# Expert weights kept in SBUF and copied by ScalarE into a ring, in place of a fetch for each block

## What was changed

All eight first-layer matrices are loaded once into `w1_all`, by four transfers that SyncE issues in the last slots of the attention stage. The ring of eight fetched matrices becomes a ring of four in `kb[0]`, which is free by then. ScalarE, at the end of each of its slots, reads the expert of block b + 3 into a register and copies that matrix and bias from `w1_all` into the ring. TensorE waits for that copy in place of a transfer. SyncE fetches rows alone, ScalarE issues no fetches in the expert stage.

```diff
+LATE = 16 * (E // 2) * 3
+W1 = KC * D + KC
+W1_RING = 4
...
-        w1_sb = [sb(f"w1_{i}", [P, KC * D + KC]) for i in range(RING)]
+        w1_all = sb("w1_all", [P, E, W1])
+        w1_sb = [kb[0][:].rearrange("p t f -> p (t f)")[:, W1 * i:W1 * (i + 1)] for i in range(W1_RING)]
...
-        def fetch_w1(eng, b, q):
-
-            ex = eng.value_load(tab[0:1, 1, bass.ds(b, 1)], min_val=0, max_val=E - 1)
-            wait(eng, gelu_done, b - RING + 1)
-            eng.dma_start(w1_sb[q][:], w1b[bass.ds(ex, 1)].rearrange("a p f -> p (a f)")).then_inc(w1_in[q], 16)
...
+            def late_w1(e):
+                sp.dma_start(w1_all[:, bass.ds(e, 2), :], w1b.rearrange("e p f -> p e f")[:, bass.ds(e, 2)]).then_inc(late_in, 16)
...
             for k in range(E + 2, pairs - 2):
+                late_w1(2 * (k - E - 2))
                 slot(k, k % 2)
...
-                if not act_fetches(b, q):
-                    fetch_w1(sp, b, q)
...
-                pe.wait_ge(w1_in[q], 16 * (turn + 1))
+                pe.wait_ge(w1_done, b + 1)
...
-                                         lhsT=w1_sb[q][:, kc * D + ic * P:kc * D + (ic + 1) * P],
+                                         lhsT=w1_sb[q % W1_RING][:, kc * D + ic * P:kc * D + (ic + 1) * P],
...
-                ahead = 3
-                if not known and q == (EARLY - ahead) % RING:
+                if not known and q == RING - W1_RING + 1:
                     act.wait_ge(tab_done, 2)
-                if (not known or b + ahead < blocks) and act_fetches(b + ahead, (q + ahead) % RING):
-                    fetch_w1(act, b + ahead, (q + ahead) % RING)
+                if not known or b + 3 < blocks:
+                    copy_w1(b + 3, q + 3)
+
+            def copy_w1(b, q):
+                ex = act.value_load(tab[0:1, 1, bass.ds(b, 1)], min_val=0, max_val=E - 1)
+                wait(act, gelu_done, b - W1_RING + 1)
+                act.copy(w1_sb[q % W1_RING], w1_all[:, bass.ds(ex, 1), :].rearrange("p a f -> p (a f)")).then_inc(w1_done, 1)
...
                 copy_xbt(0, 0)
+                act.wait_ge(tab_done, 1)
+                act.wait_ge(late_in, LATE)
+                copy_w1(0, 0)
                 copy_xbt(1, 1)
+                copy_w1(1, 1)
                 gelu(0, 0)
                 copy_ot(n + 1)
                 copy_xbt(2, 0)
+                copy_w1(2, 2)
...
-            act.wait_ge(tab_done, 1)
+            copy_w1(3, 3)
```

More of the change, by code:

```diff
@@ L242, in flamingo_block @@
         xb_in = [sem(f"xb_in{i}") for i in range(RING)]
-        w1_in = [sem(f"w1_in{i}") for i in range(RING)]
+        w1_done = sem("w1_done")
         xbn_done, xbt_done, xbt_out = sem("xbn_done"), sem("xbt_done"), sem("xbt_out")
@@ L322, in spread_v @@
                 eng.dma_start(vb[i][H * t:H * t + H, 4 * s + c, :], y_v[i][H * t:H * t + H, :]).then_inc(vb_in[i], 16)
-        def fetch_w1(eng, b, q):
-            ex = eng.value_load(tab[0:1, 1, bass.ds(b, 1)], min_val=0, max_val=E - 1)
-            wait(eng, gelu_done, b - RING + 1)
-            eng.dma_start(w1_sb[q][:], w1b[bass.ds(ex, 1)].rearrange("a p f -> p (a f)")).then_inc(w1_in[q], 16)
-        def act_fetches(b, q):
-            return q % 2 == 1 and not (isinstance(b, int) and b < RING)
         @block.sync
@@ L572, in end @@
                 transpose_a(n + 1)
-                pe.wait_ge(late_in, 16 * E)
+                pe.wait_ge(late_in, LATE)
                 pe.wait_ge(tab_done, 1)
@@ L733, in gelu @@
                     last = act.activation(ht[i][:, ic, :], h_ps[i][:, ic * P:(ic + 1) * P], ACT.Gelu,
-                                          bias=w1_sb[q][:, KC * D + ic:KC * D + ic + 1])
+                                          bias=w1_sb[q % W1_RING][:, KC * D + ic:KC * D + ic + 1])
                 last.then_inc(gelu_done, 1)
@@ L1196, in _ @@
             slots(dve, pre, slot, end, first=6, step=4)
-            dve.wait_ge(late_in, 16 * E)
+            dve.wait_ge(late_in, LATE)
             m = last_batch
```

## The program it belongs to

```python
x = x + tanh(g_xattn[0]) * xattn(layernorm(x), ctx, Wq, Wk, Wv, Wo)
# ffn on xf = layernorm(x):
idx = argmax(softmax(xf @ Wg + bg), axis=-1)
h = gelu(einsum('th,ehi->tei', xf, W1) + b1)      # 8 experts, W1 256x256 each
y = einsum('tei,eih->teh', h, W2) + b2
x = x + tanh(g_ffn[0]) * take_along_axis(y, idx)  # one expert per token
```

## The kernel as it stood

| | |
|---|---|
| time, median of 3 runs | 307.79 us (306.58 to 308.95) |
| profiled execution | 308.72 us, span 306.7 us, mean granted clock 0.983 |
| busy share | PE 93%, PEld 72%, DVE 68%, POOL 43%, ACT 28% |
| chain that ended last | PE 76%, DVE 7%, SP's queue 5%, issue 4%, ACT 1%, DMA 1% |
| DMA | 51.41 MB, 168 GB/s mean; 194 GB/s from 215 to 306 us |

### One profiled run, no edit

One profiled execution on the slowest core, in us unless ns is written; L12 is line 12 of the kernel. 1 busy time (PEld: TensorE's weight loads), 2 busy tenths in 40 slices (PEclk: granted clock), 3 DMA queues, 4 the chain that ended last, 5 costly groups with the idle time before them and its releaser, 6 DMA issues.

```text
span 306.7 us, 9861 instructions
## 1 busy us (share of the span) xinstructions
PE 284.5 (93%) x3181; PEld 219.5 (72%) x3182; DVE 209.3 (68%) x611; ACT 84.8 (28%) x219; POOL 130.6 (43%) x157
## 2 busy tenths in 40 slices
PE   8999999999999999999999999799689888999970
PEld 7557677677677676776776777678579777889860
DVE  6576667786686696885885889675888454656550
ACT  1021321321302303213213023323244343454420
POOL 9512032162552533624615527407576344344541
PEclk9999999999999999999999999899999999999995
DMA  7576345476475564664553323367779787677610
GB/s 268 184 198 159 73 122 158 108 217 184 153 215 162 178 212 118 211 174 132 156 160 95 106 71 99 85 174 217 191 228 273 237 267 208 175 249 223 205 62 0
DMA packets 35483, 51.41 MB, mean 168 GB/s; under 512 B 8189, under 2 KB 18558, under 8 KB 35456
## 3 DMA queue, kind: packets, MB, share of 16 engines
q1 hardware_dynamic: 20240, 25.69, 31.7%
q10 hardware_dynamic: 11808, 16.81, 17.6%
q0 software_dynamic: 3408, 8.59, 7.6%
HBM read 32.99 MB, written 10.60 MB: 142 GB/s over the span
## 4 chain that ended last, share of the span: by engine, by line
PE 76%; DVE 7%; SPq 5%; issue 4%; ACT 1%; POOL 1%; ACTq 1%; DMA 1%; DVEq 1%; POOLq 0%
PE ps_pr L402 16%; PE ps_qo L410 16%; PE ps_so L435 8%; PE ps_av L456 8%; PE ps_tr L604 5%; PE ps_av L616 5%; PE ps_so L604 4%; PE ps_to L616 4%; PE ps_tr L444 3%; PE ps_pr L592 2%; PE ps_to L469 2%; SPq L322 2%; SPq L314 2%; PE ps_av L533 2%; ACTq L314 1%
## 5 line engine op out<-in xcount | busy, mean ns | idle before, releaser
L402 PE MATMUL ps_pr<-sb_wkv,sb_ct 128*128 128x512 f32 x128 | 62.2, 610 | 0.3 <-DVE sb_y_v L792 0.3
L664 ACT ACTIVATE sb_pe_x<-sb_pe_x 128x512 f32<-128x512 f32 x16 | 10.1, 631 | 111.8 <-DVE sb_pe_x L813 111.8
L1243 POOL TENSOR_SCALAR sb_ve<-sb_mv 128x2 f32<-128x2 f32 x16 | 3.5, 221 | 87.9 <-DVE sb_mv L782 84.3
L402 PEld LDWEIGHTS ps_pr<-sb_wkv,sb_ct 128*128 128x128 f32 x128 | 22.8, 192 | 19.9 <-issue 19.3
L1258 POOL DMA_INDIRECT routed_rows<-sb_xs,sb_pos_i x32 | 32.6, 1018 | 8.3 <-issue 8.0
L798 DVE STREAM_TRANSPOSE sb_y_q<-sb_q_n 128x512 f32<-128x512 f32 x16 | 17.3, 1081 | 26.8 <-ACT sb_q_n L659 26.8
L410 PE MATMUL ps_qo<-sb_wog,sb_ot 128*128 128x264 f32 x128 | 33.1, 404 | 1.2 <-ACT sb_ot L675 1.1
L410 PEld LDWEIGHTS ps_qo<-sb_wog,sb_ot 128*128 128x128 f32 x128 | 25.1, 198 | 11.7 <-issue 6.2
L435 PE MATMUL ps_so<-sb_kb,sb_y_q 128*32 128x128 f32 x1024 | 31.0, 273 | 0.5 <-DVE sb_y_q L798 0.5
L456 PE MATMUL ps_av<-sb_vb,sb_at 128*32 128x128 f32 x1024 | 31.3, 274 | 0.0
L456 PEld LDWEIGHTS ps_av<-sb_vb,sb_at 128*32 128x32 f32 x1024 | 27.0, 110 | 5.1 <-issue 5.1
(11 more groups left out here) (142 smaller groups left out, 475.1 us busy)
## 6 DMA issues: line engine op xcount, KB each, us to landing
sb_w<-w_in_ SPq DMA_DIRECT2D x24, 257.0 KB, 3.0
sb_kb<-sb_y_k SPq DMA_DIRECT2D x124, 32.0 KB
sb_vb<-sb_y_v SPq DMA_DIRECT2D x124, 32.0 KB
sb_w<-w_in_ ACTq DMA_DIRECT2D x15, 257.0 KB, 3.4
sb_ct<-ctx_in ACTq DMA_DIRECT2D x15, 256.0 KB, 3.0
sb_x<-x_in ACTq DMA_DIRECT2D x15, 256.0 KB, 3.5
sb_xt<-xt_in_ ACTq DMA_DIRECT2D x14, 256.0 KB, 4.6
sb_xb<-routed_rows SPq DMA_DIRECT2D x25, 134.0 KB, 2.7
```

What stands on the lines that cost most here:

```text
L402: last = pe.matmul(pr[:, s * 512:(s + 1) * 512], lhsT=ct[i][:, kc, s, :], rhs=wkv[:, kc, :], start=(kc == 0), stop=(kc == KC - 1))
L664: act.activation(pe_x[:], pe_x[:], ACT.Exp, scale=float(H) ** -0.5).then_inc(exp_done, 1)
```

## On the chip

The edit saved 2.7% of the run time.

| | before | after |
|---|---|---|
| time, median of 10 runs | 309.47 us | 300.54 us |
| ratio after / before | | 0.973 (95%: 0.970 to 0.977) |
| span of the profiled execution | 306.7 us | 299.8 us |
| Gelu of block 10 to Gelu of block 38, each block | 2.23 us | 1.96 us |

What follows compares the result with a forecast made beforehand. ScalarE was to set the expert stage's pace at 2.26 us a block against 2.23 before: +1 us over 28 blocks, with 2 us allowed for sooner rows, about 307 us. Predicted 306.5 us, range 301 to 312.5.

Steps and rivals of the forecast that it cites:

- a change within 1%: Whole kernel: the outcome given the highest chance, 0.38, beside 0.33 for faster and 0.29 for slower by over 1%.
- weights that were fetched too late: Expert stage: odd blocks' weights, ordered two slots ahead, land late and cause most of some 7 us of stalls; change removes them.
- ScalarE's block: Expert stage, changed kernel: ScalarE's work per block sums to 2.26 us, good to about 0.1, and sets the pace.
- gap of 0.14: Term of ScalarE's block: about 0.14 us from the Gelu pair to the next operation.
- the 0.76 us with the register's load: Term of ScalarE's block: 0.76 us from the block copy's start to the next operation at a register's place, load included.
- the case that the load hides behind the Gelus: Expert stage: if ScalarE's register load hides, the block falls back to TensorE's 1.97 us, time near 300; no chance given.
- The 2 us allowed for token rows that land sooner: Ahead of block 10: rows come sooner as SyncE issues no weights between them; VectorE's routing holds most, so 2 us allowed.
- the four late transfers: Attention stage: TensorE is busy throughout, so the four late transfers are hidden; no size given.

## Review

### Why the prediction was wrong

The forecast was 306.5 us, within 301 to 312.5, with a change within 1% as the likeliest case. The kernel took 300.54 us, 2.7% less than before.

**The main cause of the gain is that TensorE no longer waits for weights that were fetched too late, and this step was right.** Before, ScalarE issued an odd block's weights about 3 us before TensorE wanted them, and they landed after 3.4 us in the median and up to 5.0 us. TensorE stood still ahead of odd blocks, some 7 us over 28 blocks (2.23 us a block against 1.98). The prediction named these waits, sized them at 7 us, and had the change remove them. The proof is a run of the kernel before with one number changed, ScalarE's fetches issued five blocks ahead in place of three. With all the DMA traffic still there, its first layers of block 10 and block 38 were 55.15 us apart; before they are 62.32 us apart, in the changed kernel 55.16. Its time was 302.62 us, 1.9% less than the kernel before in the same session (0.8 to 3.0%). The bandwidth was not the cause: the changed kernel with 256 KB of dead weight traffic put back for each block took 300.28 us.

On this the Trainium skill, page "DMA: Bandwidth & Descriptors", section "Rules for kernel authors", says to issue a DMA early and to wait on its semaphore late. The run with five blocks of lead agrees: ScalarE's fetches took 3.6 us to land in it, in the median, and TensorE did not wait for them.

**The step that failed is ScalarE's block, which was put at 2.26 us and so was to give the whole 7 us back.** The prediction added up five terms as if they followed one another: Gelu pair 0.63, a gap of 0.14, 0.76 from the block copy to the next operation at a register's place, 0.63 for the weights, 0.1 to the next Gelu. A run in which ScalarE copied each matrix three times, twice into rings that nobody reads, made ScalarE the pace, and its starts show what the terms are when nothing is waited for: 0.51, 0, 0.26, 0.52 and 0. The sum is 1.29 us, an estimate, well under TensorE's 1.98. So the changed kernel runs at TensorE's pace and keeps the whole gain, 7.5 us from the Gelu of block 10 to that of block 38. The two dead copies cost 11.1 us (311.66 us, in another session; 10.4 us over the 28 blocks in the traces), one alone cost nothing that shows (300.78 us): ScalarE's slack is above 0.5 us a block and below 1.05.

Two things were mis-sized. First, records of consecutive operations on ScalarE overlap: copies whose record is 0.62 us start 0.52 us apart, so the sum of records is too long by 0.1 us for each operation. The Trainium skill, page "ScalarE: Activation LUTs", section "What ACT_TABLE_LOAD costs", says that back-to-back ACTIVATEs overlap by about 93 ns. The trace agrees, with 0.62 - 0.52 = 0.10 us, for copies too. The gap of 0.14 us was no work of ScalarE either. Behind the Gelu that starts at 264.24 us in the kernel before, the block copy begins at 265.01. It waited for TensorE's transposition of that block, whose record ends at 264.98.

Second, the 0.76 us with the register's load was read from an engine that had nothing else to do. There it is a delay that anyone can see (0.72 us in the changed kernel as well). It is no cost of throughput: with a backlog the load runs behind the earlier operations and 0.26 us are left, the time of the block copy alone.

The first is enough for the outcome. With the delay of the load in full, the block is 0.51 + 0.72 + 0.53 = 1.76 us, an estimate from the starts in the changed kernel and in the run with three copies, and still below 1.98. The prediction did name a time near 300, for the case that the load hides behind the Gelus. That number came true, but not in that way: in the changed kernel the load does not hide, and the block falls back to TensorE's pace all the same. The timeline of before showed the overlap (the record of one Gelu is 0.36 us, that of the pair 0.63), but not what the load costs under a backlog, as ScalarE had none in that kernel's expert stage.

**The 2 us allowed for token rows that land sooner, ahead of block 10, were not seen in the profiled run.** The first layer of block 0 started 1.1 us sooner (203.76 us against 204.82), but the Gelu of block 10 came 0.6 us later. In between, TensorE's clock fell to its lower level, a granted clock of 0.50, for a time (stretch, length, busy us of PE, PEld, DVE, ACT and POOL, granted clock, DMA share, GB/s; after, then before):

```profile
195.00:200.00 5.00, 3.33 (x18) 2.57 (x18) 2.31 (x8) 2.75 (x5) 1.83 (x3) 1.00 0.25 64
215.00:219.00 4.00, 2.31 (x17) 1.98 (x18) 3.37 (x13) 1.52 (x4) 1.48 (x2) 0.80 0.22 69
219.00:223.00 4.00, 4.00 (x16) 3.53 (x15) 3.75 (x19) 1.45 (x4) 2.60 (x3) 0.50 0.46 138
```

```profile
195.00:200.00 5.00, 3.27 (x10) 2.52 (x11) 2.37 (x8) 2.60 (x4) 1.90 (x3) 0.74 0.34 89
215.00:219.00 4.00, 1.73 (x16) 1.35 (x15) 2.99 (x13) 1.00 (x3) 1.67 (x3) 1.00 0.78 218
219.00:223.00 4.00, 3.63 (x25) 3.33 (x26) 3.79 (x18) 1.27 (x4) 2.53 (x3) 1.00 0.60 132
```

Each of the two executions has one such stretch between the stages, at different places: 195 to 205 us before, 217 to 225 us after. Eight first-layer matmuls took 1.91 us in it after, where they take 1.06 at full clock. In the run with the dead weight traffic the clock was at 0.50 from 219 to 221 us and at 1.00 again from 223 us, and the first layers of block 0 and block 10 were 27.21 us apart, beside 28.61 us in the changed kernel and 27.28 us before. So the longer stretch cost some 1.4 us, an estimate from these two distances, and without it the ten blocks take what they took before. What moved the stretch was not tried and stays open. The attention stage hid the four late transfers, as forecast.

### What to carry to other kernels

When waits fall on every second block and the other half of the fetches is on time, look at the lead of the late half before anything is moved into SBUF: here one number, three blocks ahead made five, gave the expert stage the same pace as the whole change (1.97 us a block). To see whether an engine can take on more work, add up the distances between starts of operations that follow one another without waiting, not the lengths of their records, and don't count a delay seen on an idle engine as work. Doubling and then tripling the suspected work finds the engine's limit: here the second copy was free and the third was not.

### What the runs showed of the hardware

- With a backlog, ScalarE's load of a register cost no time of its own: no gap was left between the block copy and the weight copy at that register's place, where 0.35 us had been.
- At a DMA share of 0.80 to 0.83 (245 to 257 GB/s) over 52 us, TensorE never waited for a transfer that had been issued early enough. Landing took longer, 3.5 us for the row fetches at 0.80 in place of 2.0 at 0.42.
- With ScalarE at its limit, the records of its operations grew longer (0.87 us for a copy that took 0.62), while the starts stayed 0.52 us apart. The length of a record then is more than the engine's work; what it holds was not tried.
